# First layer's update in a four-layer graph network: half-height first products and half-width output products

### Which function is being tuned?

```python
x = _layernorm(x + _L0_gnn_ref(x, src, dst, edge_attr_32, ...))   # layer 0, the one changed

def _L0_gnn_ref(nodes, row, col, edge_features, mW1, mb1, mW2, mb2, uW1, ub1, uW2, ub2):
    msg_in = jnp.concatenate([nodes[row], nodes[col], edge_features], axis=-1)
    messages = _mlp(msg_in, mW1, mb1, mW2, mb2)
    aggregated = jax.ops.segment_sum(messages, col, num_segments=nodes.shape[0])
    upd_in = jnp.concatenate([nodes, aggregated], axis=-1)        # 128 wide
    return _mlp(upd_in, uW1, ub1, uW2, ub2)                       # relu(upd_in @ uW1 + ub1) @ uW2 + ub2
x = _layernorm(x + _L1_gnn_ref(...))   # layers 1, 2, 3: gathers, segment sums or maxima, 64 x 64 weights
```

### What was edited?

In both forms of the first layer's update (dense and edge) the first products take only the 64 rows in which each weight is not zero; the edge form also puts the product of the aggregate ahead of the other one. In the output products the identity term comes first over all 128 columns, and each hidden tile is then multiplied by the 64 filled columns of `w_out_a` into its own half of the output, so that `w_out_b` is no longer read. The other layers call the same helper with an offset of 0 and do the same products as before.

```diff
             def products(o, width, terms, s):
                 for q in range(CT):
-                    for k, (a, w) in enumerate(terms):
-                        last = pe.matmul(o[0:P, q * width:(q + 1) * width], a[:, q * P:(q + 1) * P], w,
-                                         start=k == 0, stop=k == len(terms) - 1)
+                    for k, (a, w, lo) in enumerate(terms):
+                        n = w.shape[1]
+                        last = pe.matmul(o[0:P, q * width + lo:q * width + lo + n], a[:, q * P:(q + 1) * P], w,
+                                         start=k == 0, stop=k == len(terms) - 1, skip_group_check=True)
                 last.then_inc(s, 1)
...
             def dense0(n):
...
-                pe.matmul(b0[:, 0:CE], w_upd_top[:, :], d_rowsT[0][:, :], start=True, stop=True)
-                pe.matmul(b1[:, 0:CE], w_upd_bot[:, :], d_rowsT[0][:, :], start=True, stop=True).then_inc(d_hm, 1)
+                pe.matmul(b0[:, 0:CE], w_upd_top[0:D, :], d_rowsT[0][0:D, :], start=True, stop=True)
+                pe.matmul(b1[:, 0:CE], w_upd_bot[D:D2, :], d_rowsT[0][D:D2, :], start=True, stop=True).then_inc(d_hm, 1)
                 yield
                 pe.wait_ge(d_relu, n + 1)
-                products(b0, D2, ((d_hid[0], w_out_a[:, :]), (d_hid[1], w_out_b[:, :]), (d_rowsT[0], center2[:, :])), d_mm[0])
+                products(b0, D2, ((d_rowsT[0], center2[:, :], 0), (d_hid[0], w_out_a[:, 0:D], 0), (d_hid[1], w_out_a[:, 0:D], D)), d_mm[0])
...
             def layer0(t, c):
...
-                pe.matmul(b0[:, 0:CE], w_upd_top[:, :], e_rowsT[c][:, :], start=True, stop=False)
-                pe.matmul(b0[:, 0:CE], w_upd_agg[:, :], e_agg[c][:, :], start=False, stop=True)
-                pe.matmul(b1[:, 0:CE], w_upd_bot[:, :], e_rowsT[c][:, :], start=True, stop=True).then_inc(upd_hid[c], 1)
+                pe.matmul(b0[:, 0:CE], w_upd_agg[0:D, :], e_agg[c][0:D, :], start=True, stop=False)
+                pe.matmul(b0[:, 0:CE], w_upd_top[0:D, :], e_rowsT[c][0:D, :], start=False, stop=True)
+                pe.matmul(b1[:, 0:CE], w_upd_bot[D:D2, :], e_rowsT[c][D:D2, :], start=True, stop=True).then_inc(upd_hid[c], 1)
                 yield
                 pe.wait_ge(upd_relu[c], t + 1)
-                products(b0, D2, ((e_hid[c], w_out_a[:, :]), (e_hidS[c], w_out_b[:, :]), (e_rowsT[c], center2[:, :])), prod[c])
+                products(b0, D2, ((e_rowsT[c], center2[:, :], 0), (e_hid[c], w_out_a[:, 0:D], 0), (e_hidS[c], w_out_a[:, 0:D], D)), prod[c])
```

More of the change, by code:

```diff
@@ L741, in dense_linear @@
                 pe.wait_ge(d_ev[l], n + 1)
-                products(d_bank[l], D2, ((d_rowsT[l], w[:, :]),), d_mm[l])
+                products(d_bank[l], D2, ((d_rowsT[l], w[:, :], 0),), d_mm[l])
             def dense2(n):
@@ L805, in layer1 @@
                 again(pe, biased[c], 1, y.n0 + t)
-                products(b0, D2, ((e_agg[c], w_l1[:, :]),), prod[c])
+                products(b0, D2, ((e_agg[c], w_l1[:, :], 0),), prod[c])
             def layer2(t, c):
@@ L824, in layer2 @@
                 again(pe, biased[c], 1, y.n0 + t)
-                products(b0, D2, ((e_srcT[c], w_gamma[:, :]),), prod[c])
+                products(b0, D2, ((e_srcT[c], w_gamma[:, :], 0),), prod[c])
             def layer3(t, c):
@@ L837, in layer3 @@
                 pe.wait_ge(z_relu[c], t + 1)
-                products(b0, D, ((e_rowsT[c], w_l3[:, 0:D]), (e_hid[c], center2[:, 0:D])), prod[c])
+                products(b0, D, ((e_rowsT[c], w_l3[:, 0:D], 0), (e_hid[c], center2[:, 0:D], 0)), prod[c])
             phases(pe, (dense0, dense1, dense2, dense3), (layer0, layer1, layer2, layer3), counts)
```

### What does the profiler show before the change?

The page is one execution under the profiler, slowest core; times in us unless marked ns, Lnnn a source line. Parts: engine busy times, 40 slices in busy tenths (PEclk is TensorE's granted clock), DMA queues, the critical chain, the costliest instruction groups (busy, mean ns, idle before and its releaser), DMA issues.

```text
span 2897.1 us, 41985 instructions
## 1 busy us (share of the span) xinstructions
PE 1999.1 (69%) x11409; PEld 1544.7 (53%) x11409; DVE 1785.2 (62%) x3473; ACT 1068.8 (37%) x2227; POOL 1695.5 (59%) x1993
## 2 busy tenths in 40 slices
PE   1788887788887887877677677766676555555554
PEld 1555565555565776766566566666666433333332
DVE  3345444444446888888888878888888533333332
ACT  0344444444444444444444444444444211111111
POOL 4777777777774666655555533333333367666766
PEclk9899999899998888899999987888887676777776
DMA  3333323232321111135555533333333322222221
GB/s 93 55 63 68 67 63 73 61 62 63 71 64 41 40 36 36 40 93 138 137 139 142 139 94 97 96 96 96 95 97 94 92 59 62 62 63 63 63 64 47
DMA packets 300363, 226.22 MB, mean 78 GB/s; under 512 B 80007, under 2 KB 258140, under 8 KB 300252
## 3 DMA queue, kind: packets, MB, share of 16 engines
q1 hardware_dynamic: 249136, 187.64, 24.9%
q0 software_dynamic: 51200, 38.27, 6.8%
HBM read 155.83 MB, written 74.66 MB: 80 GB/s over the span
## 4 chain that ended last, share of the span: by engine, by line
POOL 29%; PE 24%; issue 23%; DVE 14%; ACT 7%; DMA 1%; POOLq 1%; DVEq 1%; SPq 0%; ACTq 0%
PE bank L715 14%; POOL e_rows L612 11%; POOL slot_table L616 7%; POOL e_src L612 6%; POOL out_dram L616 4%; PE bank L706 3%; DVE d_x L1009 2%; DVE d_u L1018 2%; ACT d_hid L867 2%; ACT d_sq L848 2%; DVE e_agg L1085 2%; ACT e_sq L848 1%; PE bank L755 1%; PE bank L727 1%; PE bank L789 1%
## 5 line engine op out<-in xcount | busy, mean ns | idle before, releaser
L612 POOL DMA_INDIRECT e_src<-edge_rows,e_idx x600 | 592.0, 987 | 264.5 <-issue 147.4
L612 POOL DMA_INDIRECT e_rows<-in_x_dram,e_idx x400 | 405.0, 1012 | 147.4 <-issue 106.7
L848 ACT ACTIVATE d_sq<-d_u 125x512 f32<-125x512 f32 x400 | 247.5, 628 | 497.1 <-DVE d_u L1018 371.7
L789 PE MATMUL bank<-ident,e_src 125*64 125x125 f32 (+1 forms) x600 | 124.3, 366 | 336.9 <-DMA e_src<-edge_rows,e_idx 242.5
L607 POOL COPY e_idx<-source_row 125x4 int32 (+1 forms) x150 | 31.4, 209 | 450.2 <-PE bank L789 384.7
L1018 DVE TENSOR_TENSOR d_u<-bank,bias 125x512 f32<-125x512 f32 x300 | 199.2, 680 | 149.4 <-PE bank L715 147.6
L1009 DVE TENSOR_TENSOR d_x<-d_u,d_inv 125x512 f32<-125x512 f32 x400 | 277.2, 693 | 13.7
L789 PEld LDWEIGHTS bank<-ident,e_src 125*64 125x64 f32 (+1 forms) x600 | 83.7, 160 | 362.2 <-issue 355.7
L612 POOL DMA_INDIRECT e_slot<-slot_table,e_idx x200 | 214.4, 1072 | 85.2 <-issue 47.3
L1003 DVE TENSOR_REDUCE d_var<-d_sq 125x8 f32<-125x512 f32 x400 | 257.9, 674 | 2.0 <-ACT d_sq L848 1.5
L616 POOL DMA_INDIRECT out_dram<-e_new,e_idx x200 | 198.0, 990 | 99.4 <-issue 49.3
(11 more groups left out here) (183 smaller groups left out, 4948.3 us busy)
## 6 DMA issues: line engine op xcount, KB each, us to landing
e_mask<-same_row SPq DMA_DIRECT2D x150, 250.0 KB, 4.6
edge_rows<-e_new SPq DMA_DIRECT2D x150, 224.0 KB
e_rows<-edge_rows SPq DMA_DIRECT2D x150, 224.0 KB
d_rows<-in_x_dram SPq DMA_DIRECT2D x100, 224.0 KB
out_dram<-d_x SPq DMA_DIRECT2D x100, 224.0 KB
e_mask<-forget_row SPq DMA_DIRECT2D x50, 250.0 KB, 4.4
e_src<-edge_rows,e_idx POOLq DMA_INDIRECT x600
e_rows<-in_x_dram,e_idx POOLq DMA_INDIRECT x400, 2.5
```

The source lines that it names most:

```text
L612: pool.indirect_dma_start(out=o, out_offset=None, in_=table, in_offset=bass.IndirectOffsetOnAxis(ap=idx_all[c][:, k:k + 1], axis=0)).then_ ...
L789: last = pe.transpose(b1[0:width, q * P:(q + 1) * P], e_src[c][:, q, 0:width], ident[0:P, 0:P])
L848: act.activation(o_sq, u, ACT.Square).then_inc(squared, 1)
```

### How long did it take before?

| what | value |
|---|---|
| measured time | 2900.85 us (2900.05 to 2905.06) |
| profiled execution, its own time and its span | 2898.77 us, span 2897.1 us |
| busy share of the span: PE, PEld, DVE, ACT, POOL | 69%, 53%, 62%, 37%, 59% |
| mean granted TensorE clock | 0.846 |
| chain that ended last, by engine | POOL 29%, PE 24%, issue 23%, DVE 14%, ACT 7% |
| L715 on that chain (all products) | 14% |
| L727 on that chain | 1% |
| output products of the dense update (w_out_a), idle time of PE before them | 87.3 us, of it 87.1 for ACT d_hid L867 |
| one step of layer 0, 507.26 to 541.29 us | PE 26.92 us busy, POOL 25.71, DVE 16.07, ACT 14.14 of 34.03 |
| 960 to 1200 us (slot stage) | PE 194.32 us busy, DVE 196.12, POOL 158.79, ACT 110.05 of 240 |

### Faster or slower?

Slower: a run takes 3.9% more time than it did.

The changed kernel takes 3017.37 us (median of three, 3010.38 to 3019.67) against 2900.85: a ratio of 1.0392, 95% interval 1.0361 to 1.0423, slower by about 117 us. The profiled execution has a span of 3018.0 us at a mean granted TensorE clock of 0.754, against 2897.1 us and 0.846 before. The work per engine hardly moved: DVE 1788.0 us busy (1785.2 before), ACT 1073.3 (1068.8), POOL 1694.2 (1695.5). PE rose from 1999.1 to 2077.9 with the same 11409 passes.

A forecast was written before the change was run, and what follows sets the result against it. GpSimd was taken to bound the first layer's stage, and dense updates to stand on the chain only in the slot stage. One overlapped pass less a shape change, 26 x (0.42 - 0.09) = 8.6 us, gave 2892 us, range 2879 to 2904.

The forecast's parts named there:

- 26 blocks of 0.33 us saved: Dense first products: 26 x (0.42 - 0.09) = 8.6 us saved, to 2892 us.
- the slowest rival: Dense updates: no overlap, two shape changes each, as much again in layers 1 and 2, 14 us, 2914 us; slower 0.08.
- One pass of overlap, 0.42 us less 0.09 for a change of shape, gained on each of 26 blocks: Dense first products: second's first pass runs beside first's last, 8.6 us saved in all; overlap given 0.6.
- its other branch, both passes overlapped: Dense first products: both passes run side by side, 26 x 0.75 = 19.5 us saved, to 2881 us; no separate chance.
- this wait in layers 1 and 2: Layers 1 and 2: output products wait for ScalarE's hidden rows, 87.1 us over the page, so earlier first products buy little.
- Only the slot stage has the dense updates on its chain of waits: Of the stages the 100 dense updates run through, only the slot stage has them on the chain, L715 at 35.4%.
- Output products gain nothing from 64 columns: First layer's output products: 64-column passes cost the same 0.11 us as 128-column ones, so 16 of 24 narrowed passes save nothing.
- Layer 0's edge stage set by GpSimd, so the edge form buys nothing: First layer's stage: GpSimd's gathers, scatters and issue gaps set the pace, so shortening 50 edge updates may not move the end.

### Why was the prediction wrong?

**The main cause of the outcome.** The change makes TensorE stream less ahead of and within the dense update's output products, and its granted clock falls from the 2.4 GHz level to the 1.2 GHz level, most often in these output products, which VectorE waits for. The two first products, run together, take 1.04 us instead of 1.78; the output products keep their 24 passes and their pace but stream a third fewer columns (per group of six passes 2 x 128 + 4 x 64 = 512 instead of 768). The granted clock of the slot stage fell from 0.87 to 0.68 and that of layer 1 from 0.94 to 0.71. A block's 24 output passes, straight on the chain of waits, took 5.27 us instead of 2.89 in the slot stage, and 5.34 instead of 2.90 in layer 1. They took over 3 us in 23 of 26 blocks of the slot stage (one before) and in 23 of 27 of layer 1 (none before), 40 and 46 us more in all. The slot stage, layer 1 and layer 2 grew by 42.3, 47.1 and 18.9 us, 108 of the 121 us between the two profiled spans. With the first products alone changed the kernel took 2941.25 us, with the output products alone 2917.67, with both 3017.37 (2900.85 before). What shows that it is the smaller amount of matmul work and not the half-height tiles: the kernel before with one full-height first product left out took 2940.32 us, and with narrow output products besides 3026.56 us (slot stage at 0.71, layer 1 at 0.72). It does less work, has no half-height tile, and loses as much time.

**The step that failed: every price was taken at the clock of before.** The prediction added up gains and costs of single passes as they stood in the trace before, 26 blocks of 0.33 us saved. Neither this sum nor a rival had a term for a clock that changes; the slowest rival priced changes of shape, 2914 us. Yet the profile before showed that TensorE did not keep the high level: the slot stage stood at 0.87, each block has a wait of 2.5 us for VectorE, and the eight transposes behind it took 1.72 us there, where at the high level (in layer 1) they take 0.90. What the runs showed in its place is the 2.4 us that a block's output passes lose at the low level. The Trainium skill, TensorE: Matmul & The Clock Gate, section Part 1: The HAM clock gate, says that the gate sets the clock by how busy the engine has been recently. The traces agree in the direction: with one first product less and nothing else changed, the granted clock of layer 1 went from 0.94 to 0.86. The busy share of the profile does not tell when it falls: in the changed kernel TensorE was busy for all of 2.90 us at a clock of 1.00, and the output products right behind had 0.51.

**One pass of overlap, 0.42 us less 0.09 for a change of shape, gained on each of 26 blocks: mis-sized, and lost again behind it.** The overlap is complete: both passes of the second product run beside the first's, starts 0.01 us apart, and 0.74 us is saved (1.04 instead of 1.78) where the forecast took 0.33; its other branch, both passes overlapped, had 0.75. The Trainium skill, TensorEngine Tiling (Array Packing), section Key Properties, says that different tiles can execute in parallel; the trace agrees, with those 0.01 us. The gain did reach the output products in 16 of the 26 blocks of the slot stage: they began 2.9 us after the first product instead of 3.6. In 13 of these 16 the output passes then took 4.8 to 5.3 us instead of 2.9, which is more than the gain. In the other 10 blocks ScalarE's hidden rows set the start and hid all or part of the gain: in one at the high clock they began 3.68 us after the first product (1110.35 to 1114.03), the last 0.74 of them waiting, against 3.67 in a block before (1052.17 to 1055.84). ScalarE does two squares and a square root first, and the squares wait for VectorE:

```profile
1111.36 1.23 ACT L849 ACTIVATE d_sq<-d_u 125x512 f32<-125x512 f32 x2 [1.92 <-DVE d_u L1019]
1112.55 0.30 ACT L852 ACTIVATE d_std<-d_var,col_eps 125x8 f32<-125x8 f32 x1
1112.75 1.23 ACT L868 ACTIVATE d_hid<-bank,col_ub 128x500 f32<-128x500 f32 x2
```

The prediction had seen this wait in layers 1 and 2, rightly (85.6 of the 87.1 us before the output products lie there, 0.2 in the slot stage), and not asked how close ScalarE stood behind TensorE in the slot stage.

**Only the slot stage has the dense updates on its chain of waits: wrong.** That was read from one stretch. In layer 1 of the kernel before, the chain goes through a block's 24 output passes as well (2.90 us from 1514.45 on), behind ScalarE's hidden rows. An earlier first product buys little there, as the prediction says, but slower output passes cost their full time: layer 1 lost most, 47.1 us.

**Output products gain nothing from 64 columns: right on their pace, wrong as a price.** At the high clock six passes, four of them narrow, take 0.65 us as six wide ones do. But the prediction took equal time for no effect. With the narrow output products alone the kernel took 17 us longer, 10 of them in layer 1, where the clock fell from 0.94 to 0.82. There the output products themselves kept their 2.8 us; the eight transposes behind them took 1.72 us instead of 0.90.

**Layer 0's edge stage set by GpSimd, so the edge form buys nothing: right for the edge form.** With the edge form alone changed the kernel took 2901.86 us, a ratio of 1.0007. But the dense blocks in that stage were taken to have no effect at all, and the stage grew by 12.8 us, though GpSimd sets its pace. All kernels in which the dense first products got shorter show it (+13 to +15 us), those with them unchanged do not (+1). In them GpSimd's gathers of node rows are slower: in the changed kernel 400 gathers at 1049 ns on average instead of 1012 make 15 us (1046 to 1054 in the other such kernels, 1015 and 1016 in those without). Which operation of another engine they now meet was not isolated; that stays open.

**What stays open.** What makes the clock fall is shown only as the amount of matmul work taken away; shorter streaming and the idle time that takes its place were not told apart. The counting products, one column each, run just ahead of the output products in the slot stage; that they help to bring the clock down was not tried by itself, and layer 1 loses as much without them. Why the two parts together cost more than their sum, 117 us against 58, is not explained. The kernels with a product left out compute wrong values for half of the nodes, and do the same work otherwise.

### What carries over to other kernels?

Removing matmul work that is not on the path can cost time. Where TensorE has idle stretches in every step and its granted clock is already below 1 (here 0.87 in the slot stage), or near it (0.94 in layer 1), find the products that are on the path and price these at 1.2 GHz too (here 5.3 us instead of 2.9 per block) before trusting a gain. Fewer columns in passes whose pace does not follow the columns, and a product that is overlapped while another engine sets the next start, saved nothing here and left TensorE with less to stream. Two parts that cost 41 and 17 us alone cost 117 together, so a change of this kind is tried whole and in parts. The mean clock is not enough to go by: two filler products of 128 x 500 added to the changed kernel behind each block's output products raised it from 0.68 to 0.76 in the slot stage and made the kernel 59 us slower (3076.56 us), as the products on the path stayed at the low level.

### What did the runs show of the hardware?

- Two float32 products of 64 rows by 500 columns, in the two halves of the array and into two banks, start 0.01 us apart in each of their two passes; the pair takes 1.04 us to the next instruction, against 1.78 for two of full height.
- In the changed kernel the granted clock fell from 1.00 to 0.51 in the middle of a run of back-to-back passes, with no idle time at that point, and in another block after twelve of 24 passes.
- At the low level six output passes take 1.28 us, narrow or not (wide pairs 0.42 us apart), and at the high level 0.65 us: 24 passes cost 2.5 us more or less by the clock alone.
- Leaving one 128 x 500 product of each dense block out altogether made a kernel 39 us slower.
- With narrow output products alone, the passes that lost the high level in layer 1 were those behind the next wait (eight transposes 1.72 us instead of 0.90), and the narrow ones kept it.
